# Twenty pieces of weight preparation, three step orders per engine, and an output projection head by head in a graph network of four layers

**Profiler page.** How to read it: one execution, slowest core, us unless ns; L and a number is a source line. 1 busy time by engine, 2 the same in 40 slices (tenths; PEclk the granted TensorE clock), 3 DMA queues, 4 the chain that set the end, 5 groups by cost and what they waited for, 6 DMA issues and landing times.

```text
span 1169.0 us, 24151 instructions
## 1 busy us (share of the span) xinstructions
PE 1056.8 (90%) x7936; PEld 997.6 (85%) x7936; DVE 758.6 (65%) x3192; ACT 849.1 (73%) x2537; POOL 750.4 (64%) x1008
## 2 busy tenths in 40 slices
PE   2578999999999999999999999999999999999863
PEld 1467999999999999999999999999999999998852
DVE  3755666676676666776776667766766667676532
ACT  3336788787778887777777877777788878777652
POOL 3425666666767666667767666667676666676642
PEclk9769999999999999999999999999999999999995
DMA  7000000000100000000110100000001000000000
GB/s 238 19 19 19 20 19 28 23 7 28 29 29 27 29 29 28 2 29 28 29 27 29 29 28 10 20 28 28 28 28 29 28 24 24 20 10 11 10 10 18
DMA packets 40413, 32.61 MB, mean 28 GB/s; under 512 B 2528, under 2 KB 40032, under 8 KB 40160
## 3 DMA queue, kind: packets, MB, share of 16 engines
q1 hardware_dynamic: 39712, 30.55, 8.7%
q10 hardware_dynamic: 576, 0.52, 0.2%
HBM read 22.68 MB, written 8.39 MB: 27 GB/s over the span
## 4 chain that ended last, share of the span: by engine, by line
PE 69%; DVE 13%; POOL 8%; issue 5%; ACT 2%; DMA 2%; DVEq 0%; SPq 0%; ACTq 0%; POOLq 0%
PE bank_d L577 24%; PE bank_c L577 18%; PE bank_b L577 15%; PE bank_a L577 7%; DVE x L1133 4%; POOL p L444 3%; POOL norm_rstd L389 2%; DVE bank_b L1205 2%; PE bank_c L570 2%; DVE h_s L1248 2%; DVE bank_a L1143 1%; DMA xt_s<-x_t_in_dram 1%; DVE bank_b L1167 1%; PE bank_d L789 1%; PE bank_c L708 1%
## 5 line engine op out<-in xcount | busy, mean ns | idle before, releaser
L450 POOL TENSOR_TENSOR h_l<-h_s,h_h 128x512 fp32r<-128x512 f32 x128 | 161.5, 1285 | 5.6 <-ACT h_h L949 5.6
L917 ACT COPY proj<-bank_c 128x344 f32<-128x344 f32 x192 | 85.5, 446 | 73.6 <-PE bank_c L577 70.3
L577 PE MATMUL bank_c<-p_t,proj 128*128 128x128 f32 x1024 | 134.5, 275 | 2.6 <-ACT p_t L937 1.6
L577 PEld LDWEIGHTS bank_c<-p_t,proj 128*128 128x128 f32 x1024 | 126.3, 191 | 4.8 <-ACT p_t L937 2.0
L389 POOL TENSOR_TENSOR norm_rstd<-norm_var_eps,half_c 128x2 f32<-128x2 f32 x160 | 110.2, 696 | 7.9
L577 PE MATMUL bank_c<-wh_h,xt_l 128*128 128x344 f32 x384 | 105.4, 356 | 6.8 <-DVE xt_l L1217 2.9
L471 POOL TENSOR_SCALAR elu<-elu 128x512 f32<-128x512 f32 x128 | 79.5, 621 | 48.5 <-ACT elu L942 48.5
L1248 DVE SCALAR_TENSOR_TENSOR h_s<-elu,bank_c 128x512 f32<-128x512 f32 x128 | 87.7, 685 | 34.9 <-POOL elu L471 31.9
L417 POOL TENSOR_TENSOR x_l<-x,x_h 128x512 fp32r<-128x512 f32 x32 | 41.6, 1300 | 98.8 <-ACT x_h L896 98.8
L942 ACT ACTIVATE elu<-bank_c 128x512 f32<-128x512 f32 x128 | 76.6, 598 | 34.4 <-PE bank_c L577 32.7
L931 ACT ACTIVATE p<-z,neg_max 128x128 f32<-128x128 f32 x256 | 100.0, 405 | 0.4 <-DVE neg_max L1236 0.3
(11 more groups left out here) (182 smaller groups left out, 3410.1 us busy)
## 6 DMA issues: line engine op xcount, KB each, us to landing
xt_s<-x_t_in_dram SPq DMA_DIRECT2D x64, 128.0 KB, 2.3
x<-x_in_dram SPq DMA_DIRECT2D x32, 256.0 KB, 3.3
out_dram<-result SPq DMA_DIRECT2D x32, 256.0 KB, 3.4
proj<-ah_in_dram SPq DMA_DIRECT2D x1, 1024.0 KB, 9.7
wh_stage<-wh_in_dram SPq DMA_DIRECT2D x4, 256.0 KB, 8.4
h_s<-wo_in_dram SPq DMA_DIRECT2D x1, 1024.0 KB, 7.8
p<-w_t_in_dram SPq DMA_DIRECT2D x1, 512.0 KB, 10.7
p_t<-ff_in_dram SPq DMA_DIRECT2D x2, 256.0 KB, 5.8
```

Of the source, the lines that this page charges most:

```text
L450: pool.tensor_tensor(h_l[:, h, :, :, :], h_s[:, h, :, :, :], h_h[:, h, :, :, :].bitcast(F32), ALU.subtract).then_inc(h_lo, 1)
L577: last = nc.tensor.matmul(dst, left, right, start=(k == 0), stop=(k == len(pairs) - 1 and not open_end))
L917: nc.scalar.copy(proj3[:, b, third * FILL:(third + 1) * FILL], bank_c1[:, 0:FILL]).then_inc(head_proj_kept, 1)
```

**Timings so far.**

| what | value |
|---|---|
| median of 3 runs | 1167.88 us (1167.39 to 1170.61) |
| profiled execution, its own time | 1170.85 us |
| its span in the trace | 1169.0 us |
| TensorE matmul busy | 1056.8 us (90%) |
| TensorE weight loads busy | 997.6 us (85%) |
| ScalarE, VectorE, GpSimd busy | 849.1, 758.6, 750.4 us |
| chain that ended last: TensorE, VectorE, GpSimd | 69%, 13%, 8% |

**Computes.**

```python
x = layernorm(x + L0(x))   # attention: Wh = x@W; softmax over neighbours of leaky(s_i + d_j); attn @ Wh
x = layernorm(x + L1(x))   # attention to 128 features, concat([attn @ h, h])
x = layernorm(x + L2(x))   # deg * (x@Wi + b) + adj @ (x@Wj)
x = layernorm(x + L3(x))   # 4 attention heads, elu, concat (1024) -> output attention, elu
                           # -> ffn = relu(o@w1+b1)@w2+b2; layernorm(ffn+o)*gamma+beta
```

**Patch.** The preparation of the weights is cut into 20 steps on ScalarE, GpSimd and VectorE (the hidden weights by half, the feed-forward weights one by one, the output weights by half, the reductions with the attention vectors by head), each weight has semaphores of its own, and their loads are issued in later turns. Each engine's list has three orders: for the first four units (`early`), units 4 to 27 (`main`) and the last four (`late`). `d_project` waits for the low part of one head before the six matmuls of that head. Matmuls, copies and other operations on the data keep their number and shape, but for the preparation pieces. The diff, cut to its core (the lists of SyncE, ScalarE, GpSimd and VectorE are rewritten in the manner of TensorE's):

```diff
+    def early(self, lag, step, *which):
+        if self.t - lag < EARLY:
+            self.at(lag, step, *which)
+    def main(self, lag, step, *which):
+        if EARLY <= self.t - lag < LATE:
+            self.at(lag, step, *which)
+    def late(self, lag, step, *which):
+        if self.t - lag >= LATE:
+            self.at(lag, step, *which)
+EARLY, LATE = 4, 28
-LAST_LAG = 8
+LAST_LAG = 11
...
-            def low_heads(s):
+            def low_heads(s, c):
...
-                low(wh_l[:, :, 2 * H:HCOLS], wh_s, wh_h[:, :, 2 * H:HCOLS], WH_HI)
+                pool.wait_ge(wh_hi, c + 1)
+                low(wh_l[:, c, 2 * H:HCOLS], wh_s[:, c, :], wh_h[:, c, 2 * H:HCOLS]).then_inc(wh_lo, 1)
...
             def d_project(s, b):
                 if b == 0:
-                    pe.wait_ge(h_lo, s.n * H)
                     if s.again:
                         pe.wait_ge(o_made, s.before)
                 elif s.again:
                     pe.wait_ge(norm4.summed, s.before)
-                product((bank_d0, bank_d1)[b][:, 0:D + 2],
-                        parts(lambda k: h_h[:, k // DC, k % DC, b, :], lambda k: h_l[:, k // DC, k % DC, b, :],
-                              lambda k: wo_h[:, k, :], lambda k: wo_l[:, k, :], range(HC)))\
-                    .then_inc(projected4, 1)
+                for h in range(H):
+                    if b == 0:
+                        pe.wait_ge(h_lo, s.n * H - (H - 1 - h))
+                    for k, (left, right) in enumerate(
+                            parts(lambda k: h_h[:, k // DC, k % DC, b, :], lambda k: h_l[:, k // DC, k % DC, b, :],
+                                  lambda k: wo_h[:, k, :], lambda k: wo_l[:, k, :], range(h * DC, (h + 1) * DC))):
+                        last = nc.tensor.matmul((bank_d0, bank_d1)[b][:, 0:D + 2], left, right,
+                                                start=(h == 0 and k == 0), stop=(h == H - 1 and k == 3 * DC - 1))
+                last.then_inc(projected4, 1)
...
             def turn(u):        # TensorE; the steps of the middle units
+                u.main(8, d_turn)
+                u.main(7, c_project, 5)
+                u.main(7, c_turn, 0)
+                u.main(8, d_mix)
+                u.main(7, c_turn, 1)
+                u.main(5, b_transpose)
+                u.main(7, c_mix, 0)
+                u.main(5, b_project)
+                u.main(7, c_mix, 1)
+                u.at(5, b_scores)
+                u.main(4, a_turn)
+                u.main(8, d_ff1)
+                u.main(7, c_mix, 2)
+                u.at(7, c_mix, 3)
+                u.main(4, a_mix)
+                u.main(5, b_turn)
+                u.main(6, c_transpose)
+                u.at(8, d_ff2)
+                u.main(5, b_mix)
+                u.main(6, c_project, 0)
+                u.main(7, d_project, 0)
+                u.main(6, c_scores, 0)
+                u.main(6, c_project, 1)
+                u.main(3, a_project)
+                u.main(6, c_project, 2)
+                u.main(7, d_project, 1)
+                u.main(6, c_scores, 1)
+                u.main(5, b_convolve, 0)
+                u.main(5, b_convolve, 1)
+                u.main(6, c_project, 3)
+                u.main(3, a_scores)
+                u.main(7, d_scores)
+                u.main(5, b_conv_project, 0)
+                u.main(6, c_project, 4)
+                u.main(5, b_conv_project, 1)
...
```

More of the change, by code:

```diff
@@ L328, in _ @@
             load_x(0)
[L329 to L334, removed]
             def load_next_xt(s):
@@ L365, in turn @@
             def turn(u):
[L366 to L369, removed]
+                u.late(2, load_next_xt)
+                u.at(2, load_heads)
+                u.at(2, load_head_vectors)
+                u.at(0, load_ff)
+                u.at(3, load_l2)
+                u.main(9, store)
+                u.late(3, load_next)
+                u.early(1, load_next_xt)
+                u.late(11, store)
+                u.at(3, load_vectors)
+                u.at(3, load_out)
+                u.main(3, load_next)
+                u.early(2, load_next)
+                u.early(8, store)
+                u.main(1, load_next_xt)
             run_turns(turn)
@@ L546, in turn @@
[L546 to L551, removed]
+                u.early(3, variance_eps, norm0)
+                u.early(3, rstd, norm0)
+                u.early(4, variance_eps, norm1)
+                u.early(4, rstd, norm1)
+                u.late(6, c_head_low, 3)
+                u.late(7, variance_eps, norm3)
+                u.late(7, rstd, norm3)
@@ new lines, in turn @@
+                u.late(3, rstd, norm0)
+                u.main(4, variance_eps, norm1)
+                u.at(4, low_l2)
+                u.late(4, variance_eps, norm1)
+                u.main(7, rstd, norm3)
+                u.main(4, rstd, norm1)
+                u.late(4, rstd, norm1)
+                u.late(1, a_low)
+                u.main(4, b_low)
+                u.at(5, low_out, 1)
+                u.late(5, c_bias)
+                u.early(4, b_low)
+                u.main(5, c_bias)
+                u.main(4, b_bias)
@@ new lines, in turn @@
+                u.late(4, b_low)
+                u.late(5, c_normalise, 0)
+                u.late(4, b_bias)
+                u.main(5, c_normalise, 0)
+                u.at(3, low_ff, 0)
+                u.main(6, d_normalise)
+                u.at(4, low_heads, 1)
+                u.early(5, c_bias)
+                u.early(4, b_bias)
+                u.early(6, d_normalise)
+                u.early(5, c_normalise, 0)
+                u.early(5, c_normalise, 1)
+                u.at(4, low_head_columns)
@@ new lines, in turn @@
+                u.main(7, variance_eps, norm4)
+                u.main(5, c_normalise, 1)
+                u.late(7, variance_eps, norm4)
+                u.late(7, rstd, norm4)
+                u.early(4, variance_eps, norm2)
+                u.early(4, rstd, norm2)
+                u.late(6, d_normalise)
+                u.late(4, variance_eps, norm2)
+                u.main(4, variance_eps, norm2)
+                u.late(4, rstd, norm2)
+                u.late(5, c_normalise, 1)
+                u.late(6, d_elu_less)
@@ new lines, in turn @@
+                u.main(4, rstd, norm2)
+                u.early(6, d_elu_less)
+                u.at(5, low_out_columns)
+                u.early(7, variance_eps, norm4)
+                u.main(6, d_elu_less)
+                u.main(1, a_low)
+                u.early(6, d_output_low)
+                u.main(6, d_output_low)
+                u.late(7, shift, norm4)
+                u.main(5, c_elu_less, 0)
+                u.late(2, a_gate)
+                u.late(6, d_output_low)
+                u.late(5, c_elu_less, 0)
@@ new lines, in turn @@
+                u.early(5, c_elu_less, 0)
+                u.main(7, rstd, norm4)
+                u.early(7, rstd, norm4)
+                u.main(5, c_elu_less, 1)
+                u.early(7, shift, norm4)
+                u.early(5, c_elu_less, 1)
+                u.at(3, low_heads, 0)
+                u.main(7, shift, norm4)
+                u.main(2, a_gate)
+                u.late(5, c_elu_less, 1)
+                u.late(5, c_head_low, 0)
+                u.early(2, a_gate)
+                u.late(5, c_elu_less, 2)
@@ new lines, in turn @@
+                u.main(5, c_elu_less, 2)
+                u.at(4, low_out, 0)
+                u.early(5, c_elu_less, 2)
+                u.early(1, a_low)
+                u.at(6, d_relu_low)
+                u.early(5, c_elu_less, 3)
+                u.late(5, c_elu_less, 3)
+                u.late(5, c_head_low, 1)
+                u.main(5, c_elu_less, 3)
+                u.at(4, low_ff, 1)
+                u.early(5, c_head_low, 0)
+                u.main(5, c_head_low, 0)
+                u.main(5, c_head_low, 1)
@@ new lines, in turn @@
+                u.main(3, keep_weights, att0)
+                u.late(7, d_relu)
+                u.main(4, lean, att1)
+                u.early(6, c_head_high, 0)
+                u.main(7, d_relu)
+                u.early(7, d_relu)
+                u.at(6, c_elu_exp, 2)
+                u.early(7, d_relu_high)
+                u.main(7, d_relu_high)
+                u.main(4, exps, att1)
+                u.late(7, d_relu_high)
+                u.late(4, exps, att1)
+                u.main(6, c_elu_exp, 3)
@@ new lines, in turn @@
+                u.main(6, c_head_high, 0)
+                u.late(6, c_elu_exp, 3)
+                u.early(4, lean, att1)
+                u.early(6, c_elu_exp, 3)
+                u.main(4, keep_weights, att1)
+                u.late(6, c_head_high, 1)
+                u.early(5, c_high)
+                u.late(5, c_high)
+                u.late(6, c_head_high, 2)
+                u.late(4, keep_weights, att1)
+                u.main(5, c_high)
+                u.early(4, exps, att1)
+                u.early(6, c_head_high, 1)
```

(229 more changed lines are left out.)

372 lines of the change are left out of this document (169 added, 203 removed).

**Predicted.** The prediction took TensorE to bound the middle of the run and latency the first units. It summed 1167.9 - 13 (middle) - 6 (first units) - 3 (last unit) = 1146 us, range 1128 to 1173.

**After the run.** New time over old: 0.956, so faster.

The kernel after the change takes 1118.22 us (median of 4 runs, 1115.58 to 1120.39) against 1169.24 us for the kernel before beside it: a ratio of 0.956, with a 95% interval of 0.9533 to 0.9586. The forecast was 1146 us, with 1128 as the lower end of its range.

What follows compares the result with a forecast made beforehand.

Steps and rivals of the forecast that it cites:

- The middle: TensorE from 146 to 584 us: more cover for other engines' chains saves half of about 27 us idle time, 13 us.
- the 27 us of idle time: TensorE's idle time over some 28 middle units at 0.95 us each, of which half was taken as saved.
- A unit was taken as 31.4 us: Length of one middle unit, used to turn 13.2 us idle in 438 us into 0.95 us a unit.
- The order between the transposes of x1, their projection and the heads: Middle units: mixing before x1's projection, feed-forward and scores between heads two and three, cover other engines' chains; within the 13 us.
- strongest way to the other side: Middle units: one evacuation 0.5 us too late for TensorE in each of 28, no gain elsewhere: 14 us more, 1182 us.
- Head by head was called worth nothing in full flow: Output projection in middle units: the wait for four heads' low parts hardly shows there, so no gain was counted.
- The head: First units, bound by latency: weight preparation in small pieces and later loads delay unit 1 less; 6 us saved.
- The last unit: Output projection's 3.4 us wait for four heads' low parts: head by head and the last units' order save 3 us.

**Why the forecast had the direction but half the gain.**

The kernel became 51 us faster (1169.24 to 1118.22 us, ratio 0.956), and the forecast of 1146 us was a fall of 22. The main cause is that in full flow one unit of two graphs follows the other in 31.82 instead of 33.17 us; between unit 5 and unit 26 alone that is 29.0 us. It is the joint work of the new lists of the engines and of the output projection head by head. With the new lists and all four heads waited for at once the distance is 33.96 us and the kernel takes 1183.3 us; with head by head alone in the kernel before it is 33.15 us and 1168.6 us; with TensorE's new list and head by head, but the other engines' old lists, it is 37.96 us and 1316.6 us; with all new lists and head by head, but one order for all units, it is 31.81 us and 1131.0 us. How the gain divides among the lists of the other four engines is not shown.

*The middle was to save half of 0.95 us of idle time a unit, 13 us in all, since the matmuls stay the same and only idle time can be saved.* This step failed, on its limit and on its size: the stretch from unit 1 to unit 26 became 33.4 us shorter, more than all the 27 us of idle time that the forecast had counted. Over the same 5458 matmuls in 22 distances, idle time fell by 16.0 us (22.8 to 6.8) and matmul busy time by 13.9 us. The end of a matmul is modelled in the profile and covers the first part of a wait, so TensorE's busy share holds stalls. Timed from start to start, the first matmuls of six steps were late in each unit, 2.63 us together with the normal pace of the matmuls ahead of them; after the change the same six take 0.93 us. The limit of the possible saving was thus set too low, and halving it made it lower still.

The Trainium skill says in "Perfetto Trace Analysis", section "Identifying the Most-Contended Engine", that matmul busy time is not a good measure of how close TensorE is to the roofline, because pipelined instructions look smaller in the trace, and names the busy share of the weight loads as one of two to use instead. The trace agrees that matmul busy time is a poor measure, though here it came out too large, as it held stalls: matmuls were busy 96.9% of the middle before and 99.0% after, weight loads 92.2% and 95.5%. For the same number of matmuls the busy time of the weight loads stayed within 0.6% (673.4 and 669.2 us), where that of the matmuls fell by 2.0%.

*A unit was taken as 31.4 us.* In full flow it is 33.17 us; only the last units of the kernel before stand that close (31.55 and 30.78 us). With 33.17 the idle time comes to 1.00 us a unit instead of 0.95, so this slip cost the forecast little. A better limit lay in the start-to-start times above: the six late steps took 1.7 us a unit more than after the change.

*The order between the transposes of x1, their projection and the heads was named as what gives cover.* The mechanism is seen: the waits on x1 and on the elu result, 16.1 us over 22 distances before, are gone after, but for 0.2 us. But TensorE's order does not do it by itself. Put alone into the kernel before, its list made TensorE wait 7.6 us a unit, and the kernel took 1437.6 us. The forecast's strongest way to the other side, results placed too late for TensorE in each unit, is thus real for TensorE's list without those of the other engines; with all lists changed together it did not occur.

*Head by head was called worth nothing in full flow.* This failed, by looking at the old list alone. Under the old list it is worth 0.15% (1168.6 us). Under the new one TensorE starts the projection 2.2 us before the last low part is there, and putting the old wait and matmul order back costs 2.14 us a unit and 65 us in all. A wait that no trace shows can still be what forbids an earlier start.

*The head was to give 6 us through the pieces of weight preparation.* The size failed: unit 1's feed-forward comes 15.8 us earlier. It is neither the pieces alone nor the early order alone: with one order for all units, pieces kept, 3.2 us of it are left; with the early order kept and the loads and the preparation put back, 2.8 us. Both of these are within the 4.4 us by which two executions with equal preparation and lists differ there. With either left out unit 1's feed-forward comes 12.5 and 13.0 us later, and the kernel takes 1131.0 and 1131.6 us. The granted clock was also higher after the change: from 29 to 58 us it was 0.71 before and 0.82 after, from 58 to 87 us 0.68 and 0.88, with TensorE busier (37.4 and 43.0 of 58 us). How much of the 15.8 us that makes was not measured.

*The last unit was to give 3 us, by head by head and the order of the last units.* The stretch behind unit 26 fell by 4.8 us, and the wait of 3.38 us ahead of the last projection is gone. But the larger part comes from the order: without it the stretch is 3.5 us longer, while head by head alone in the kernel before took only 0.9 us off it, since the second graph's projection then waited 1.32 us for the norm of the unit ahead. That the sum of this step came near is in part luck.

**What to carry to other kernels.**

Where each engine works through a list of steps in order, as here, the lists of all engines are one object: test a list with its partners, and do not add up gains of single lists. Before calling a wait free, ask which earlier start it forbids. Bound the gain of a reordering by the engine's own pace from start to start, not by the idle time that the page shows. In a pipeline's first turns, place weight preparation by what the first unit needs next, together with an order that leaves room for it.

**What the runs showed of the hardware.**

Behind a wait TensorE can run below full clock and then loses more than the wait itself. TensorE's granted clock has two levels, 1.2 and 2.4 GHz, which the rows show as 0.50 and 1.00. With TensorE's new list alone in the kernel before, the eight matmuls behind a wait of 3.03 us took 2.09 us, and the mean granted clock over the 4.2 us from their start was 0.65.

```profile
367.40 2.09 PE L577 MATMUL bank_d<-wo_h,h_l 128*128 128x258 f32 x8 [3.03 <-POOL h_l L450]
369.28 1.58 PE L577 MATMUL bank_d<-wo_l,h_h 128*128 128x258 f32 x8
370.70 1.11 PE L577 MATMUL bank_d<-wo_h,h_h 128*128 128x258 f32 x8
```

All 22 waits of this length in the middle of that run are like it: the mean granted clock over the 4.2 us behind them was 0.50 to 0.65. With all new lists but the old wait for four heads, the waits ahead of the same matmuls were 2.0 us, and behind three of 21 of them the clock was lower (0.60 over 4.2 us); behind the others it was 1.00, and the eight matmuls took 1.22 us. The length of the wait alone does not decide it: behind the 3.38 us ahead of the last projection of the kernel before, the eight matmuls took 1.23 us at a granted clock of 1.00. Over the whole run the mean granted clock was 0.928 with TensorE's new list alone and 0.965 with the old wait under all new lists.
